# Four graph layers on eight cores: the last attention phase with another order of work, and its last tile in pieces

### What is the reference?

```python
q = (x @ Wq.T).reshape(B, N, NUM_HEADS, HEAD)      # here N = 64, 12 heads of 32
k = (x @ Wk.T).reshape(B, N, NUM_HEADS, HEAD)
v = (x @ Wv.T + bv).reshape(B, N, NUM_HEADS, HEAD)
a = jnp.einsum('bnhd,bmhd->bhnm', q, k) * SCALE + encoding_bias[:, None, :, :]
pad_mask = jnp.all(a == 0, axis=-1)
a = jnp.where(pad_mask[..., None], -jnp.inf, a)
a = jax.nn.softmax(a, axis=-1)
a = jnp.nan_to_num(a)
o = jnp.einsum('bhnm,bmhd->bnhd', a, v).reshape(B, N, HIDDEN)
return o @ Wo.T + bo
...
h = jnp.maximum(_layernorm(x, axis=-1), 0.0)
x = x + _L3_gnn_ref(h, adj, L3_gnn_Wq, L3_gnn_Wk, L3_gnn_Wv, L3_gnn_bv, L3_gnn_Wo, L3_gnn_bo)
```

### Which lines change?

In step 19 (`to_att`), VectorE does the first tile's bias on the scores ahead of its values. In steps 20 and 21 it does the additions to x (`a_add_x`) between the maxima and no longer behind them; the row statistics of group 23 move from step 20 to step 21, and the second tile's values in step 20 go ahead of the first maximum. Steps 22 and 23 get bodies of their own. In step 22, TensorE makes the first scores of group 23 right behind the first value projection, the values' bias is added by a product of the identity with the bias rows, ScalarE writes the values to `v_x`, GpSimd does both subtractions of the maximum, and the output products go to banks 2, 3, 4 and 7. In step 23, the second tile's mix, its copies to `o_hi` and `o_lo` and its output product are done in three pieces of 128 columns, in three banks, the first tile's output product is parted in two around that mix, and 6 warming transposes are left of 30.

```diff
@@ -228,10 +228,6 @@
         SCORE = 5
         CTX = 6
 
-        def early(F):
-
-            return F.i == LAST
-
         def ahead(g):
 
             return (g + 3).third and (g + 3).exists
...
@@ -360,7 +357,15 @@
             return pp_bank(F, f"N{j - 2 * C}")[:, 0:H]
 
         def y_bank(g, t):
+            if g.i >= LAST - 1:
+                return psum[:, ((2, 3), (4, 7))[g.i - LAST + 1][t], 0:H]
             return pp_bank(g + 1, f"Y{t}")[:, 0:H]
+
+        def mixed_of(g, t):
+            return pp_bank(g, "N0") if g.i == LAST else ob
+
+        def last_bank(c):
+            return (pp_bank(Group(LAST), "N1"), psum[:, 5, :], psum[:, 6, :])[c]
 
         def emptied(F, part):
 
@@ -544,16 +549,20 @@
                 a_shift(F, 1)
 
             def att3(g, F, X):
+                if g.i == LAST:
+                    a_weigh(g, 0)
+                    return
                 a_weigh(g, 0)
-                if g.i < LAST:
-                    a_weigh(g, 1)
-                if ahead(g):
-                    norm_root(g + 3)
+                if g.p == 1:
+                    norm_root(X)
+                a_weigh(g, 1)
                 a_add(g, 0)
                 a_add(g, 1)
-                if F and not early(F):
-                    a_shift(F, 0)
-                    a_shift(F, 1)
+                if F.i == LAST:
+                    a_add(F, 0)
+                    a_add(F, 1)
+                a_shift(F, 0)
+                a_shift(F, 1)
 
             def gcn(g, F, X):
                 if not ahead(g + -1):
...
@@ -658,9 +665,15 @@
                                                   start=(k == 0), stop=(k == 3 * C - 1))
                         else:
                             mm = nc.tensor.matmul(dst, h[:, c, row:row + P], w[:, s_, c],
-                                                  start=(k == 0), stop=(k == 3 * C - 1))
+                                                  start=(k == 0), stop=(k == 3 * C - 1) and F.i < LAST)
                         k += 1
-                mm.then_inc(sems["projected"], 1)
+                if row is None or F.i < LAST:
+                    mm.then_inc(sems["projected"], 1)
+
+            def v_bias(F, t):
+
+                nc.tensor.matmul(bank_of(F, 2 * C + t), ident, rows(F, 0), start=False, stop=True).then_inc(
+                    sems["projected"], 1)
 
             def n_score(F):
 
...
@@ -735,7 +746,7 @@
                     for c, a, v in itertools.product(range(C), (0, 1), (0, 1)):
                         w = 2 * c + v
                         mm = nc.tensor.matmul(
-                            ob[v * S:(v + 1) * S, c * P + a * S:c * P + (a + 1) * S],
+                            mixed_of(g, t)[v * S:(v + 1) * S, c * P + a * S:c * P + (a + 1) * S],
                             v_x[:, t, a, w, 0:2 * HD], p_T[:, w, a * S:(a + 1) * S],
                             start=True, stop=True, skip_group_check=True)
                 else:
@@ -747,20 +758,45 @@
                                                   v_x[:, t, a, w], start=True, stop=True, skip_group_check=True)
                 mm.then_inc(sems["mixed"], 1)
 
-            def a_out(g, t):
-
-                if not g.third:
-                    return
-                pe.wait_ge(*step("heads_low", g, t))
-                pe.wait_ge(*low_set(w_first(g.n) + 3))
-                pe.wait_ge(*bank_read(g + 1, f"Y{t}"))
+            def a_out(g, t, ks=range(3 * C)):
+
+                if 0 in ks:
+                    pe.wait_ge(*step("heads_low", g, t))
+                    pe.wait_ge(*low_set(w_first(g.n) + 3))
+                    if g.i < LAST - 1:
+                        pe.wait_ge(*bank_read(g + 1, f"Y{t}"))
+                    else:
+                        pe.wait_ge(*step("biased", Group(LAST), T - 1))
                 dst, s_, b = y_bank(g, t), w_slot(g.n, 3), t % 2
-                k = 0
+                for k in ks:
+                    c = k // 3
+                    w, o = ((w_hi, o_hi), (w_hi, o_lo), (w_lo, o_hi))[k % 3]
+                    mm = nc.tensor.matmul(dst, o[:, b, c * P:(c + 1) * P], w[:, s_, c],
+                                          start=(k == 0), stop=(k == 3 * C - 1))
+                if 3 * C - 1 in ks:
+                    mm.then_inc(sems["out_product"], 1)
+
+            def mix_last(g):
+
+                pe.wait_ge(*step("probs_kept", g, 2 * T - 1))
+                pe.wait_ge(*step("rows_kept", g, T - 1))
                 for c in range(C):
-                    for w, o in ((w_hi, o_hi), (w_hi, o_lo), (w_lo, o_hi)):
-                        mm = nc.tensor.matmul(dst, o[:, b, c * P:(c + 1) * P], w[:, s_, c],
-                                              start=(k == 0), stop=(k == 3 * C - 1))
-                        k += 1
+                    for a, v in itertools.product((0, 1), (0, 1)):
+                        w = 2 * c + v
+                        mm = nc.tensor.matmul(last_bank(c)[v * S:(v + 1) * S, a * S:(a + 1) * S],
+                                              v_x[:, T - 1, a, w, 0:2 * HD], p_T[:, w, a * S:(a + 1) * S],
+                                              start=True, stop=True, skip_group_check=True)
+                    mm.then_inc(last_mixed, 1)
+
+            def out_last(g):
+
+                b, s_ = (T - 1) % 2, w_slot(g.n, 3)
+                for c in range(C):
+                    pe.wait_ge(last_out_low, c + 1)
+                    for w, o in ((w_hi, o_hi), (w_lo, o_hi), (w_hi, o_lo)):
+                        mm = nc.tensor.matmul(y_bank(g, T - 1), o[:, b, c * P:(c + 1) * P], w[:, s_, c],
+                                              start=(c == 0 and w is w_hi and o is o_hi),
+                                              stop=(c == C - 1 and o is o_lo))
                 mm.then_inc(sems["out_product"], 1)
 
             def c_score(F):
@@ -868,28 +904,50 @@
                 a_score(F, 1)
                 a_out(g, 1)
 
+            def before_last(g, F):
+                for j in range(5):
+                    project(F, j)
+                a_turn_p(g, 0)
+                project(F, 5)
+                a_mix(g, 0)
+                a_turn_p(g, 1)
+                project(F, 2 * C)
+                a_score(F, 0)
+                a_mix(g, 1)
+                a_score(F, 1)
+                v_bias(F, 0)
+                project(F, 2 * C + 1)
+                v_bias(F, 1)
+                a_out(g, 0)
+                a_out(g, 1)
+
+            def last(g):
+                a_turn_p(g, 0)
+                keep_warm(4, 6)
+                a_mix(g, 0)
+                a_turn_p(g, 1)
+                a_out(g, 0, range(5))
+                mix_last(g)
+                a_out(g, 0, range(5, 3 * C))
+                out_last(g)
+
             def att3(g, F, X):
                 if g.lead:
                     first_att3(g, F, X)
                     return
+                if g.i == LAST - 1:
+                    before_last(g, F)
+                    return
+                if g.i == LAST:
+                    last(g)
+                    return
                 for j in range(5):
                     project(F, j)
-                if F is None:
-                    pe.wait_ge(*step("biased", g, T - 1))
-                    keep_warm(2, 8)
                 a_turn_p(g, 0)
-                if F is None:
-                    keep_warm(2, 8)
-                for j in range(5, 2 * C):
-                    project(F, j)
+                project(F, 5)
                 a_mix(g, 0)
-                if F is None:
-                    keep_warm(2, 8)
                 a_turn_p(g, 1)
-                if F is None:
-                    keep_warm(2, 6)
-                if F:
-                    turn_all(F)
+                turn_all(F)
                 project(F, 2 * C)
                 a_mix(g, 1)
                 a_score(F, 0)
...
@@ -1060,7 +1116,7 @@
                 if g.third:
                     act.wait_ge(*step("mixed", g, t))
                     act.wait_ge(*step("out_product", g + -1, t))
-                    nc.scalar.activation(o_hi[:, t % 2], ob[:, 0:H], ACT.Identity).then_inc(sems["heads_out"], 1)
+                    nc.scalar.activation(o_hi[:, t % 2], mixed_of(g, t)[:, 0:H], ACT.Identity).then_inc(sems["heads_out"], 1)
 
             def c_exps(F):
 
@@ -1116,26 +1172,68 @@
                 a_keep_o(g, 1)
                 a_exps(F, 0)
 
+            def last_nat(F, t):
+
+                act.wait_ge(*step("projected", F, 2 * C + t))
+                act.wait_ge(*step("mixed", F + -1, t))
+                src = bank_of(F, 2 * C + t)
+                for a in (0, 1):
+                    for e in (0, 1):
+                        ins = nc.scalar.activation(
+                            v_x[e * S:(e + 1) * S, t, a, :, e * HD:(e + 1) * HD],
+                            src[a * S:(a + 1) * S, e * H // 2:(e + 1) * H // 2].rearrange("p (i d) -> p i d", d=HD),
+                            ACT.Identity)
+                ins.then_inc(sems["rows_kept"], 1)
+
```

(180 more changed lines are left out.)

### What did one profiled run look like?

The page is one execution under the profiler, slowest core; times in us unless marked ns, Lnnn a source line. Parts: engine busy times, 40 slices in busy tenths (PEclk is TensorE's granted clock), DMA queues, the critical chain, the costliest instruction groups (busy, mean ns, idle before and its releaser), DMA issues. The chain is left out here.

```text
span 385.5 us, 9544 instructions; the slowest of 8 cores (384.3 to 385.5 us)
## 1 busy us (share of the span) xinstructions
PE 364.9 (95%) x3758; PEld 326.5 (85%) x3758; DVE 278.4 (72%) x701; ACT 175.6 (46%) x410; POOL 127.4 (33%) x152
## 2 busy tenths in 40 slices
PE   8999999999999999998999999999999798898976
PEld 8889998989898899987787898897788797897875
DVE  4864634445867877969768866679988999576683
ACT  3535744574545457272524624442544362343231
POOL 2120122144453624324411110115534655524240
PEclk9999999999999999999999999999999999999989
DMA  7997501200111001010102011002000000101002
GB/s 195 243 175 202 193 9 54 63 1 4 61 61 53 14 3 40 24 63 1 63 2 62 3 63 61 2 3 61 2 1 3 2 3 2 43 3 43 2 0 83
DMA packets 9404, 18.90 MB, mean 49 GB/s; under 512 B 1936, under 2 KB 6544, under 8 KB 9360
## 3 DMA queue, kind: packets, MB, share of 16 engines
q1 hardware_dynamic: 9072, 18.04, 16.5%
q10 hardware_dynamic: 288, 0.26, 0.3%
HBM read 16.72 MB, written 1.57 MB: 47 GB/s over the span
## 5 line engine op out<-in xcount | busy, mean ns | idle before, releaser
L657 PE MATMUL psum<-h_hi,w_hi 128*128 128x256 f32 x288 | 84.6, 294 | 4.2 <-DVE x_all L1453 3.2
L660 PE MATMUL psum<-w_hi,h_hi 128*128 128x384 f32 x240 | 85.9, 359 | 1.8 <-DVE turned_or_lin L1464 1.2
L657 PE MATMUL psum<-h_hi,w_lo 128*128 128x256 f32 x288 | 81.5, 285 | 0.0
L657 PE MATMUL psum<-h_lo,w_hi 128*128 128x256 f32 x288 | 81.5, 285 | 0.0
L660 PE MATMUL psum<-w_lo,h_hi 128*128 128x384 f32 x240 | 80.4, 336 | 0.0
L660 PE MATMUL psum<-w_hi,h_lo 128*128 128x384 f32 x240 | 80.2, 336 | 0.0
L657 PEld LDWEIGHTS psum<-h_hi,w_hi 128*128 128x128 f32 x288 | 55.6, 193 | 12.2 <-issue 7.0
L657 PEld LDWEIGHTS psum<-h_lo,w_hi 128*128 128x128 f32 x288 | 55.5, 193 | 0.1
L657 PEld LDWEIGHTS psum<-h_hi,w_lo 128*128 128x128 f32 x288 | 55.4, 193 | 0.0
L660 PEld LDWEIGHTS psum<-w_hi,h_hi 128*128 128x128 f32 x240 | 45.0, 188 | 9.6 <-issue 5.8
L660 PEld LDWEIGHTS psum<-w_hi,h_lo 128*128 128x128 f32 x240 | 45.1, 188 | 0.0
(11 more groups left out here) (129 smaller groups left out, 694.5 us busy)
## 6 DMA issues: line engine op xcount, KB each, us to landing
w_raw<-w_all SPq DMA_DIRECT2D x16, 576.0 KB, 4.3
rows_all<-v_all SPq DMA_DIRECT2D x15, 192.0 KB, 8.5
w_raw<-w_all SPq DMA_DIRECT2D x9, 192.0 KB, 8.5
out<-x_all SPq DMA_DIRECT2D x8, 192.0 KB, 1.9
x_all<-x_in SPq DMA_DIRECT2D x3, 384.0 KB, 10.8
adjq<-adjs SPq DMA_DIRECT2D x1, 256.0 KB, 6.7
adjt<-adjs SPq DMA_DIRECT2D x1, 256.0 KB, 8.3
adj_n<-adjs SPq DMA_DIRECT2D x1, 256.0 KB, 8.1
```

What stands on the lines that cost most here:

```text
L657: mm = nc.tensor.matmul(dst, w[:, s_, c, o * P:(o + 1) * P], h[:, c, 0:GT], start=(k == 0), stop=(k == 3 * C - 1))
L660: mm = nc.tensor.matmul(dst, h[:, c, row:row + P], w[:, s_, c], start=(k == 0), stop=(k == 3 * C - 1))
```

### How fast was the old version?

| | before |
|---|---|
| median of 3 runs | 387.44 us (387.22 to 387.86) |
| profiled execution's own time | 387.31 us |
| its span on the slowest core (core 2) | 385.5 us |
| spans of all eight cores | 384.3 to 385.5 us |
| busy: TensorE, VectorE, ScalarE, GpSimd | 95%, 72%, 46%, 33% of the span |
| mean granted TensorE clock, 360.0 to 368.0 us | 1.00 |
| mean granted TensorE clock, 368.0 to 374.4 us | 0.73 |
| mean granted TensorE clock, 374.4 to 383.3 us | 1.00 |
| last addition to x begins | 382.67 us |

### Faster or slower?

Faster: a run takes 2.2% less time than it did.

| | before | changed |
|---|---|---|
| median | 387.56 us (387.22 to 387.86, 4 runs) | 378.89 us (378.65 to 379.21, 4 runs) |
| ratio to before | | 0.9777, 95% interval 0.9760 to 0.9794 |
| profiled execution's own time | 387.31 us | 379.09 us |
| its span, slowest core | 385.5 us | 377.3 us |
| spans of all cores | 384.3 to 385.5 us | 376.1 to 377.3 us |

The change made the kernel faster by 8.67 us, 2.2%.

The account below looks back on a forecast made before the run. It took the kernel as bound by TensorE's waits for a busy VectorE in the last phase's early groups, and by the two-tile softmax chain, mostly on VectorE, in the last group: 387.4 - 4.0 - 3.5 = 379.9 us, range 377.2 to 383.2.

Parts of the forecast that it names:

- The term for the last group: Last group: 4.8 us off VectorE's softmax chain, less returns, plus earlier scores, about 4.5; less 1.0 for the clock: 3.5 us.
- Earlier groups, 4.0 us: Groups 19 to 21: waits for x and values shrink by 5.0 us, less about 1.0 that comes back: 4.0 us.
- the waits for x and two of the three for values as gone: Groups 19 to 21: 3.2 us of TensorE's waits for x go, and 1.8 of the 3.5 for values.
- 1.0 us that would return: Groups 19 to 21: a short wait at the first boundary and a later weighing of group 21's second tile, about 1.0 us.
- doing the first bias ahead of the values in step 19: Group 19: exchanging bias and values gives little alone, since VectorE stays full.
- Last group, values and subtractions off VectorE, 4.8 us less 0.5: Last group: two 1.46 us value writes and two 0.95 us subtractions leave VectorE; GpSimd's longer subtraction returns about 0.5.
- Bias products, about 0.5 us each and partly hidden: Last group: the products that add the values' bias cost TensorE about 0.5 us each, partly hidden.
- Scores earlier, about 1 us: Last group: scores ahead of the mix start the softmax chain about 1 us earlier.
- The clock, 1.0 us taken off: Last group: with fewer warming transposes TensorE's sparse stretch may lie over the last products, so 1.0 us is taken off.
- The end in pieces gives little: Last group's end: cutting it in pieces gives little, since half of the first tile's product lies in it.

### Why the prediction came out as it did

The prediction had 379.9 us, in a range of 377.2 to 383.2, made of 4.0 us in the last phase's earlier groups and 3.5 us in the last group. The measured time was 378.9 us against 387.6 before. The direction and the range held, and so did both mechanisms, TensorE's waits for VectorE and the softmax chain. The term for the last group was too small, 3.5 for a measured 4.9, and the step that failed is the clock: the prediction took 1.0 us off for a clock that would fall, and the trace shows 0.7 us won by one that no longer does. Without these two the terms are 4.5 and 4.2 us.

**The main cause.** The kernel was bound at two places by VectorE's order and load. In steps 19 to 21 TensorE waited for additions to x, for values and for a bias that VectorE reached late; in the last group a softmax chain on VectorE, from the first bias to the second weighing, set the end. With the edits to steps 19 to 21 alone the kernel took 383.6 us against 387.7, ratio 0.9898 (0.9883 to 0.9912). The other half, 4.9 us by the traces of core 2, is in the last group: that softmax stretch fell from 14.18 to 9.96 us and began 1.3 us earlier, and 0.6 us were lost behind it. Of the 4.2 us by which the stretch shrank, 0.7 is TensorE's clock: on the four cores where it had not fallen the stretch took 13.47 to 13.48 us before.

**Earlier groups, 4.0 us: the sum was right, and its parts were not.** The prediction took the waits for x and two of the three for values as gone, 5.0 us, less 1.0 us that would return, and gave next to nothing for doing the first bias ahead of the values in step 19. From the first scores of step 19 to the first projection of step 22 the changed kernel's trace is 3.9 us shorter and that of the early edits alone 4.0. Waits for x fell from 3.2 to 0.7 us and the two for values from 1.8 to 0.4, so 3.9 us in place of 5.0; the second tile's scores of step 19 wait 0.3 us in place of 1.8, where the prediction had named the first scores and counted little. Against that, step 20 has waits of 0.6 us for values, 0.5 for the copied queries, 0.4 for the copied probabilities and 0.4 without a releaser, more than the 1.0 that was taken off. The last two were no new ones: core 3 of the kernel before has them too, 0.41 and 0.37 us. By the starts of the steps on core 2, 0.85 us is won before step 20, where only the exchange in step 19 lies (step 20's first projection is at 305.67 us before, and not at about 309), 1.76 in step 20 and 1.33 in step 21. That the parts came to 4.0 again is in part luck.

TensorE's clock has no part in it. On five cores of the kernel before, core 2 among them, it fell behind the wait of 1.8 us (0.72 on core 2 from 306 to 312 us), and slow products filled time in which TensorE waits on the other cores: it was busy 9.91 us of the ten from 309 to 319 on core 2 and 9.22 on core 3. But the stretch took 49.11 to 49.19 us on all eight, three of which had 1.00 throughout.

**Last group, values and subtractions off VectorE, 4.8 us less 0.5: right in kind, and the 0.5 was not lost.** With the two value writes put back on VectorE the kernel took 382.4 us, 3.5 more, and with the two subtractions put back 380.7, 1.8 more. The prediction took 0.5 us off since GpSimd's subtraction is longer, 1.47 us against 0.95. That step failed: VectorE has the other tile to work on meanwhile, and the first exponential is done 0.8 us before VectorE asks for it. But of the two value writes only the second lay between the first bias and the second weighing; the first stood ahead of the first bias.

**Bias products, about 0.5 us each and partly hidden: no loss is seen.** They hold TensorE for 0.84 and 0.65 us. VectorE has no idle entry beside them, and the output products behind them end at 365.99 us, ahead of the end of the weighing (366.09) that the next transposes wait for as well. No run has them alone.

**Scores earlier, about 1 us: counted on top of a saving that is partly the same.** The first bias begins 1.3 us earlier than it did. The prediction had added the earlier scores and the first value write gone from ahead of that bias (1.5 us), which together give these 1.3 us. With the scores late and the values off VectorE the bias began 12.8 to 12.9 us behind the first projection of step 22, against 12.6 before, so the write's going gives nothing by itself; that earlier scores give nothing behind that write is read from VectorE's order, and no run shows it. The second scores were missed. With both scores put back to where they had been and all else as changed, the kernel took 381.5 and 381.9 us, about 2.8 more: 1.5 since the first bias began later, and 1.2 in the stretch behind it, where the second bias waited 1.07 us for its scores. So the undone parts add up to 3.5 + 1.8 + 2.8 + 0.2 (for the last tile whole) = 8.3 us for a gain of 4.9: they overlap, and the values were put back where both lie in the chain.

**The clock, 1.0 us taken off: wrong, and with the wrong sign.** The prediction feared that TensorE's clock, 0.73 from 368.0 to 374.4 us before, would now be low over the last products, as fewer warming transposes are left. It stayed at 1.00 on core 2 from 346.6 us to the end, and on all eight cores from 301 to 374. TensorE was busy 8.66 us of the 9.0 before 366 us and 7.69 us of the 9.0 behind; the long waits are gone, but that this is why the clock held is not shown by itself. What the fall had cost can be read from the kernel before: from the first projection of step 22 to the end it took 33.4 to 33.6 us on the four cores whose clock fell and 32.7 on the four whose clock did not. It came about through the second exponential. ScalarE does it behind its copy of the first tile's probabilities, and that copy waits for TensorE's transposes: it began 22.67 us behind the first projection of step 22 on core 2 and 21.96 on core 1, and VectorE waited 0.90 and 0.18 us for the exponential. With twelve warming transposes added ahead of the second output product of step 22, which held the clock at 1.00 from 360 to 374 us, the kernel before became 0.7 us faster, ratio 0.9982 (0.9972 to 0.9992).

**The end in pieces gives little: right.** With the last tile's mix, copies and product whole the kernel took 379.1 us, 0.2 more and within the intervals. TensorE then waits 0.74 us for the copied probabilities ahead of the last mix, time which the pieces fill with products of the first tile, but the work that is left behind the mix is longer by nearly as much.

**Not named in the prediction.** ScalarE now does the second exponential ahead of the copies of the first tile's probabilities, and VectorE's wait for it is gone: 0.90 us where the clock had fallen, 0.18 where it had not. The write of the first tile's `o_lo` has moved into the softmax stretch, 0.5 us. Behind the second weighing 0.6 us were lost: the first tile's transposes wait for the last output products of the step before (end 365.99) and for GpSimd's weighing (end 366.09), so the second tile is ready before TensorE is.

What stays open is how the 4.0 us of the earlier groups part between the moved statistics, the additions and the exchange in step 19. The runs had them together; the steps' starts say only where the time went.

### What carries over to other kernels?

Where one engine has no idle entry from the first to the last operation of a chain, moving an operation off it is worth its whole duration even to an engine that takes half as long again, as long as there is a second tile to work on; check when the result is asked for, not how long the operation takes. Count a saving ahead of a join once: two things that both had to end before the same operation give together what the later of them gives. Compare the cores of one execution before calling a fall of the clock harmless: here one fall cost nothing and another 0.7 us, by whether the work that it slowed released the chain. Cutting the last tile into pieces pays only where the engine behind it would idle, so look first whether another tile's work fills that gap.

### What did the runs show of the hardware?

TensorE's granted clock fell in the kernel before behind waits of 1.8 us (step 19) and 1.7 us (step 22), with short products next to them (48 of 32x64 in 0.78 us, behind the first wait and ahead of the second). These are TensorE's rows of step 22 (start, us, what, idle before):

```profile
365.25 0.78 PE L710 MATMUL psum<-k_T,q_T 32*64 32x64 f32 x48
367.71 0.41 PE L761 MATMUL psum<-w_hi,o_hi 128*128 128x384 f32 x1 [1.69 <-DVE v_x L1326]
367.96 0.34 PE L761 MATMUL psum<-w_hi,o_lo 128*128 128x384 f32 x1
368.14 0.46 PE L761 MATMUL psum<-w_lo,o_hi 128*128 128x384 f32 x1
368.41 0.52 PE L761 MATMUL psum<-w_hi,o_hi 128*128 128x384 f32 x1
368.73 0.52 PE L761 MATMUL psum<-w_hi,o_lo 128*128 128x384 f32 x1
```

Products that began 0.18 us apart begin 0.32 us apart, which is the lower level, 1.2 in place of 2.4 GHz, some 0.4 us after TensorE had gone back to work. The Trainium skill, "TensorE: Matmul & The Clock Gate", in "A second HAM failure mode: psum-queue depth-cycling", tells of a kernel whose short idle times between groups of matmuls let the clock go back and forth between two levels; this trace agrees: the clock fell behind a wait of 1.69 us and was at 1.00 again from 374.4 us.

Not every core does it: from 360 to 374 us the kernel before had a granted clock of 0.88 on cores 0, 2, 5 and 7, and 1.00 on the other four, with the same wait. Nor does every such wait: core 2 waited 1.71 us ahead of its projections at 349.80 us and had 1.00 behind it, while in the execution of the kernel with twelve more transposes the same wait of 1.71 us was followed by 0.83. So the wait alone does not decide, and what does is not shown here. In its profiled execution the changed kernel had 1.00 on all eight cores from 301 to 374 us. The fall in step 22 cost 0.7 us on its cores and that in step 20 nothing.
